# Ids of tile 0 read onto all partitions; picks of tiles 0 to 2 and folds of the weights in another order

## What was changed

The ids of tile 0 are also read, as 32-bit integers, straight from the input onto all 128 partitions (third on SyncE's queue, into a part of `cw` that is not in use yet); VectorE converts them to f16 and makes the one-hot tiles of tile 0 before it adds the two halves of the packed weights, where before it did so after them, from the spread copy. ScalarE no longer issues the spread of tile 0, and issues that of tile 1 behind its copies of the dense inputs. TensorE's picks of tile 0 stand after base products 12 and 16 in place of 17 and 21, and those of tile 2 one to two groups of `triples` earlier. VectorE places the second picks of tile 1 after the second `fold_within` and `fold_across`, not before them. The function `one_hots` itself is only moved up.

```diff
@@ -21,7 +21,7 @@
 PARTS = 3
 FIRST_HOT = 0
 
-PICKS_AT = [17, 21]
+PICKS_AT = [12, 16]
 
 
 STACK = [(0, 0, 0), (DENSE, 1, 0), (2 * DENSE, 2, 0), (64, 0, 1), (64 + DENSE, 1, 1), (96, 0, 2)]
@@ -204,6 +204,8 @@
         fold_kl = cw[:, :, :].rearrange("p s h -> p (s h)")[:, 0:2 * U0 * STRIPE].rearrange(
             "p (n x c) -> p n x c", n=2, x=U0)
 
+        ids_0 = cw[:, :, :].rearrange("p s h -> p (s h)")[:, 2 * U0 * STRIPE:2 * U0 * STRIPE + HOTS * P].bitcast(i32)
+
         cb_own_turned = uv_mem[:, 0:OWN_SLOTS * P]
         fold_uv = uv_mem[:, :].rearrange("p (n x c) -> p n x c", n=2, x=HALF - U0)
 
@@ -238,7 +240,7 @@
         s_ident0, s_ident, s_rows = sem("s_ident0"), sem("s_ident"), sem("s_rows")
         s_parts = sem("s_parts")
         s_ids_16, s_ids_d = sem("s_ids_16"), sem("s_ids_d")
-        s_row_no = sem("s_row_no")
+        s_row_no, s_ids_0 = sem("s_row_no"), sem("s_ids_0")
         s_packed = sem("s_packed")
         s_wz_added = sem("s_wz_added")
         s_ones = sem("s_ones")
@@ -304,6 +306,8 @@
         def _(sp):
             sp.dma_start(idx_all[:, :, :], ap["idx"]).then_inc(s_idx, 16)
             sp.dma_start(ids_i[:, :], ap["hot_ids"]).then_inc(s_ids, 16)
+            sp.dma_start(ids_0, ap["hot_ids"][0:1, :].partition_broadcast(P).rearrange("p a j -> p (a j)")
+                         ).then_inc(s_ids_0, 16)
             sp.dma_start(wpack_all, ap["wa"]).then_inc(s_pack, 16)
             sp.dma_start(wpack_t, ap["wb"]).then_inc(s_pack, 16)
             w2_half = [slice(i * HALF, (i + 1) * HALF) for i in range(2)]
@@ -375,6 +379,17 @@
 
         @block.vector
         def _(dve):
+            def one_hots(t):
+
+                dve.wait_ge(ids_ready[t % 2], 16 * (t // 2 + 1))
+                for i in range(2):
+                    wait(dve, rows_picked[i], hot_count(t - 1))
+
+                for c in range(HOT_CHUNKS):
+                    last = nc.vector.tensor_scalar(one_hot[0:HOT_P, c, :, :], ids_b[t % 2][0:HOT_P, :, 0:P],
+                                                   row_no[:, c:c + 1], None, ALU.is_equal)
+                last.then_inc(one_hot_ready, 1)
+
             nc.vector.memset(dense_s, 0.0).then_inc(s_parts, 1)
             for p in range(2):
                 last = nc.vector.memset(et[p][:, :, C_ONE:C_ONE + 1], 1.0)
@@ -404,6 +419,12 @@
                                     ).then_inc(s_parts, 1)
 
 
+            dve.wait_ge(s_ids_0, 16)
+            nc.vector.tensor_copy(ids_b[0][:, :, 0:P], ids_0.rearrange("p (j s) -> p j s", s=P)).then_inc(ids_ready[0], 16)
+            dve.wait_ge(s_row_no, 1)
+            one_hots(0)
+
+
             dve.wait_ge(s_pack, 32)
             nc.vector.tensor_tensor(wpack_all, wpack_all, wpack_t, ALU.add).then_inc(s_packed, 1)
 
@@ -475,17 +496,6 @@
                 last = nc.vector.tensor_tensor(o, o, term, ALU.add)
                 last.then_inc(s_fold, 1)
 
-            def one_hots(t):
-
-                dve.wait_ge(ids_ready[t % 2], 16 * (t // 2 + 1))
-                for i in range(2):
-                    wait(dve, rows_picked[i], hot_count(t - 1))
-
-                for c in range(HOT_CHUNKS):
-                    last = nc.vector.tensor_scalar(one_hot[0:HOT_P, c, :, :], ids_b[t % 2][0:HOT_P, :, 0:P],
-                                                   row_no[:, c:c + 1], None, ALU.is_equal)
-                last.then_inc(one_hot_ready, 1)
-
             def place_rows(t, i):
                 dve.wait_ge(rows_picked[i], hot_count(t))
                 fields = ROUNDS[i]
@@ -560,8 +570,6 @@
                     last = nc.vector.memset(prod[h][:, :, at:at + 1], 1.0)
             last.then_inc(s_prodc, 1)
 
-            dve.wait_ge(s_row_no, 1)
-            one_hots(0)
             dve.wait_ge(s_hot, 16)
             hot_rows = hot_n[0:HOT_P]
             for i in range(PARTS):
@@ -594,10 +602,10 @@
             fold_within(0)
             place_rows(1, 0)
             fold_across(0)
-            place_rows(1, 1)
             dve.wait_ge(s_fold, 1)
             fold_within(1)
             fold_across(1)
+            place_rows(1, 1)
             transposed(1, 0)
             products(1, 0, 0)
             transposed(1, 1)
@@ -647,13 +655,12 @@
 
             act.wait_ge(s_ident, 1)
             zero().then_inc(s_zero[0], 1)
-            act.wait_ge(s_ids_d, 16)
-            for t in range(2):
-                spread_ids(act, t)
             for i, ts in enumerate(DENSE_TURNS):
                 act.wait_ge(s_dn_ps, i + 1)
                 copy(dense_t[:, ts[0] * P:(ts[-1] + 1) * P],
                      dense_bank[i][0:STACK_ROWS, 0:len(ts) * P]).then_inc(s_dn_ev, 1)
+            act.wait_ge(s_ids_d, 16)
+            spread_ids(act, 1)
 
             act.wait_ge(s_own0, 1)
             for x in range(FIELDS):
@@ -933,13 +940,13 @@
                     last = nc.tensor.transpose(bank[:, j * P:(j + 1) * P], pieces[c][0], ident[:, :])
                 last.then_inc(s_cw_ps, 1)
             triples(1, GPH, 0)
+            pick_rows(2, 0)
             triples(1, GPH, 1)
-            pick_rows(2, 0)
             triples(1, GPH + 1, 0)
+            pick_rows(2, 1)
             pe.wait_ge(s_cw_ev, len(CW_TURNS))
             z2_part(0, 0, 10)
             triples(1, GPH + 1, 1)
-            pick_rows(2, 1)
             z2_part(0, 10, N_PIECES)
             z1_part(0)
 
```

## What the kernel has to compute

```python
e = stack([tbl_f[ids[:, f]] for f in range(26)], axis=1)    # 2048 x 26 x 32
x1 = einsum('bik,bjk,hij->bhk', e, e, W1) + b1              # 128 rows
x2 = einsum('bik,bjk,hij->bhk', x1, e, W2) + b2             # 128 rows
z = sum(concatenate([x1, x2], axis=1), axis=-1)             # 2048 x 256
h = concatenate([z, dense_ctx], axis=1)                     # 2048 x 272
h = maximum(h @ W_top1 + b_top1, 0)
h = maximum(h @ W_top2 + b_top2, 0)
y = h @ W_top3
```

## Baseline

| what | value |
|---|---|
| time, median of 3 runs | 502.64 us |
| profiled execution: its own time | 502.16 us |
| profiled execution: span | 500.4 us |
| TensorE matmul busy | 458.1 us (92%) |
| VectorE busy | 324.9 us (65%) |
| ScalarE busy | 358.4 us (72%) |
| GpSimd busy | 321.2 us (64%) |
| TensorE busy from 140 to 480 us | 340.00 of 340.00 us |
| TensorE busy from 0 to 120 us, ten us at a time | 2.56, 6.91, 7.74, 8.02, 5.17, 9.09, 4.15, 2.21, 6.78, 9.80, 10.00, 8.50 us |
| gathers on GpSimd | 320, mean 1001 ns, 0.30 us apart |

### Profiler output for the unedited kernel

One profiled execution on the slowest core, in us unless ns is written; L12 is line 12 of the kernel. 1 busy time (PEld: TensorE's weight loads), 2 busy tenths in 40 slices (PEclk: granted clock), 3 DMA queues, 4 the chain that ended last, 5 costly groups with the idle time before them and its releaser, 6 DMA issues.

```text
span 500.4 us, 12726 instructions
## 1 busy us (share of the span) xinstructions
PE 458.1 (92%) x4705; PEld 439.9 (88%) x4705; DVE 324.9 (65%) x1451; ACT 358.4 (72%) x888; POOL 321.2 (64%) x327
## 2 busy tenths in 40 slices
PE   2866917799999999999999999999999999999998
PEld 2545816799999999999999999999999999999997
DVE  5399889658757585857767575757575858564000
ACT  3746826765978777787868696969687778879643
POOL 6787887777777777777777777777777775000000
PEclk9987967899999999999999999999999999999999
DMA  8614000321011111111111111010111110000000
GB/s 291 196 24 156 11 11 13 110 45 34 14 30 22 22 32 20 32 20 33 19 34 18 35 16 35 16 36 15 30 23 22 31 21 15 7 3 6 5 5 3
DMA packets 30350, 18.90 MB, mean 38 GB/s; under 512 B 20768, under 2 KB 29136, under 8 KB 30160
## 3 DMA queue, kind: packets, MB, share of 16 engines
q1 hardware_dynamic: 18016, 11.22, 7.6%
q0 software_dynamic: 10240, 5.26, 6.5%
q10 hardware_dynamic: 2032, 1.60, 1.1%
HBM read 16.63 MB, written 0.03 MB: 33 GB/s over the span
## 4 chain that ended last, share of the span: by engine, by line
PE 83%; ACT 4%; DVE 4%; issue 0%; DVEq 0%
PE ps_t L825 39%; PE ps_z L852 20%; PE ps_s L838 7%; PE ps L887 5%; PE ps L877 3%; PE ps L878 3%; ACT tt L641 2%; PE ps L894 2%; ACT bd L641 2%; PE ps_z L862 1%; DVE et L506 1%; PE ps L875 1%; DVE one_hot L485 1%; PE ps_z L860 1%; DVE late L443 1%; PE ps_z L933 1%
## 5 line engine op out<-in xcount | busy, mean ns | idle before, releaser
L371 POOL DMA_INDIRECT gathered<-in_tbl,idx_all x320 | 320.5, 1001 | 99.7 <-issue 97.2
L641 ACT ACTIVATE tt<-ps_t 32x96 f32<-32x96 f32 (+4 forms) x592 | 233.1, 394 | 83.2 <-PE ps_t L825 75.5
L825 PE MATMUL ps_t<-bd,prod 128*109 128x108 f32 (+1 forms) x2048 | 216.0, 261 | 20.7 <-ACT bd L641 19.1
L825 PEld LDWEIGHTS ps_t<-bd,prod 128*109 128x109 f32 (+1 forms) x2048 | 205.3, 172 | 25.3 <-ACT bd L641 14.7
L852 PE MATMUL ps_z<-tt,cw 128*128 128x128 f32 x928 | 117.9, 277 | 0.7 <-ACT late L714 0.7
L852 PEld LDWEIGHTS ps_z<-tt,cw 128*128 128x128 f32 x928 | 109.6, 192 | 1.1 <-issue 1.1
L535 DVE TENSOR_TENSOR prod<-et,ps_e 128x16 f32<-128x16 f32 (+3 forms) x832 | 94.6, 192 | 0.0
L541 DVE TENSOR_TENSOR prod<-et,ps_e 128x256 f32<-128x256 f32 (+2 forms) x192 | 81.8, 480 | 1.1
L641 ACT ACTIVATE bd<-et 32x864 f32<-32x864 f32 x64 | 60.3, 942 | 11.5 <-DVE et L506 10.0
L494 DVE TENSOR_REDUCE gathered<-ps_s 128x96 f32<-128x288 f32 x32 | 14.6, 457 | 76.9 <-PE ps_s L838 62.7
L485 DVE TENSOR_SCALAR one_hot<-ids_b,row_no 125x768 bf16<-125x768 f16 x160 | 55.1, 416 | 7.9 <-DMA ids_b<-hot_ids 7.9
(11 more groups left out here) (108 smaller groups left out, 235.3 us busy)
## 6 DMA issues: line engine op xcount, KB each, us to landing
gathered<-in_tbl,idx_all POOLq DMA_INDIRECT x320
ids_b<-hot_ids SPq DMA_DIRECT2D x14, 192.0 KB
late<-tt SPq DMA_DIRECT2D x144, 6.5 KB
bd<-in_zeros SPq DMA_DIRECT2D x1, 1728.0 KB
bd<-in_w2t SPq DMA_DIRECT2D x2, 832.0 KB, 12.2
late<-in_wt ACTq DMA_DIRECT2D x2, 512.0 KB
tt<-in_hot SPq DMA_DIRECT2D x1, 960.0 KB, 12.0
gathered<-in_wa SPq DMA_DIRECT2D x1, 840.0 KB, 6.4
```

Of the source, the lines that this page charges most:

```text
L371: pool.indirect_dma_start(out=gathered[:, b, f * DIM:(f + 1) * DIM], out_offset=None, in_=tables[f], in_offset=bass.IndirectOffsetOnAxis(a ...
L641: return nc.scalar.activation(dst, src, ACT.Copy)
L825: last = nc.tensor.matmul(ps_t[n][0:ROWS[n], j * RW:j * RW + QUADS * COLS], prod[h][:, r - h * HR, BASE[n]:BASE[n] + ROWS[n]], bd[p][:, r, ...
```

## A guess before measuring

Only the first 125 us, where VectorE, GpSimd's gathers and TensorE wait for one another, could change. Tile 0 gains 3.2 us, reaching 5.5 us at tile 1, tile 2's mostly given back: 502.64 less 5.5 gives 497.1 us, range 494.3 to 499.8.

## Measured

Faster: a run takes 1.1% less time than it did.

The changed kernel takes 497.23 us (median of four runs, 496.40 to 497.69) against 502.51 us before (also of four): ratio 0.9892, 95% interval 0.9873 to 0.9911, so 5.3 us less. The profiled execution took 496.4 us, its span is 494.6 us (500.4 before).

The account below looks back on a forecast made before the run.

Parts of the forecast that it names:

- one of its two gains: Second transposes on VectorE: 3.2 us gained in tile 0, and 5.5 us in tile 1.
- TensorE is busy without a gap from 140 us on: TensorE, 140 to 480 us: no gaps, so the change can give or take only in the first 125 us.
- comparisons at 7 to 11 us and table parts from 17 to 25 us: VectorE, tile 0: 3.4 us of comparisons at about 7 to 11 us, table parts from about 17 to near 25 us.
- the way to a slower kernel: Start, tiles 0 to 3: 384 KB broadcast delays weights several us, gathers come later; ends at 504 us; slower had chance 0.04.
- Picks and placing in tile 0 come six to seven us earlier: Tile 0, TensorE and VectorE: picks and placing follow the earlier table parts by six to seven us.
- the base products end near 36 us: TensorE, tile 0: base products, no longer held up, end near 36 us.
- gather 20, the last of the tile, sets the second transpose at 37.7 us: Tile 0: gather starts at 34.85 us, landing estimated 2 us; transpose moves from 40.91 to about 37.7 us, gaining 3.2 us.
- In tile 1 the wait of 4.14 us falls away: VectorE, tile 1: with placing behind the 4.1 us folds, the 4.14 us wait for the second pick disappears.
- gather 40, the last of tile 1, sets the second transpose at 67.4 us: Tile 1: gather starts at 63.68 us; transpose moves from 72.93 to about 67.4 us, not 66 us, gaining 5.5 us.
- The folds, moved together, stall GpSimd: Tile 1: VectorE's folds, moved together, stall GpSimd a little longer.
- Earlier picks in tile 2 take away two waits of TensorE: Tile 2: second pick about 4 us earlier removes TensorE waits near 110 us, of 0.67 and 0.82 us.
- gather 80, the last of tile 3, takes most of it back: Tile 3: this gather holds the tile to about 5.8 us of gain, so most of tile 2's gain is given back.

## Looking back

### Why the prediction was right in its sum and wrong in its steps

The forecast time was met, in part by luck: one of its two gains did not come, and others that it had not counted made up for it. The main cause of the 5.3 us is one moved line: VectorE places the second picks of tile 1 after the second folds of the weights, and so no longer waits 4.14 us for TensorE with the folds still to do. With that move alone the kernel took 498.74 us (ratio to the kernel before 0.9904, against 0.9892 for the whole change); with that move alone taken back from the whole change it took 501.36 us (ratio 0.9989).

- **TensorE is busy without a gap from 140 us on, so a gain ahead of it carries to the end.** Right: the first pick of tile 3 starts 5.7 us earlier and the span ends 5.8 us earlier.
- **With the ids read directly, comparisons at 7 to 11 us and table parts from 17 to 25 us.** Right, to about 1 us: they ran at 8.14 to 11.7 us and at 16.10 to 24.0 us. The broadcast of the ids ahead of the weights, feared as the way to a slower kernel, did no harm that the trace shows: the sum of the packed weights ended at 13.6 instead of 12.4 us, and the base products still started at 13.65 instead of 14.16 us, as ScalarE's copies no longer stood behind its wait for the ids.
- **Picks and placing in tile 0 come six to seven us earlier, the base products end near 36 us, and gather 20, the last of the tile, sets the second transpose at 37.7 us, a gain of 3.2 us.** This step failed. The placings came only 3.8 and 3.7 us earlier. The transpose came at 37.19 us, near the forecast but not by the forecast limit: VectorE reached it there in its own list, without a wait for gather 20, which had started at 34.43 us. The base products ended at 41.9 us and ScalarE, busy with their copies, came to the block diagonal at 42.4 us, so the triples of tile 0 began 0.5 us later than before. The chain that held them: the table parts, now earlier, held two gathers for 3.08 us each; the first transpose waited 4.16 us for gather 13, the last that it needs; TensorE waited 4.96 us for VectorE's placing of the first pick; and nine base products stood behind that pick. The prediction looked only for the last gather of the tile and not for the thirteenth, which nothing had waited for in the kernel before. With the ids of tile 0 spread through memory again and its picks back behind base products 17 and 21, the rest as changed, the kernel took 497.35 us: the part in tile 0 gave nothing that can be measured. With the second pick of tile 0 behind all base products, and a 1728 KB transfer of zeros kept off the landing of gather 20, the triples of tile 0 did start at 42.09 us, 4.4 us earlier.
- **In tile 1 the wait of 4.14 us falls away, and gather 40, the last of tile 1, sets the second transpose at 67.4 us, a gain of 5.5 us.** The wait did fall away (the folds behind it took 4.3 us, not the 4.1 us of the forecast), but the size was off and the limit another: the transpose came at 69.24 us, 3.7 us earlier, and did not wait for a gather. As TensorE had gained nothing in tile 0, VectorE, ahead by 3.7 us, waited 3.87 us for the first pick of tile 1. The forecast limit appears once tile 0 really starts earlier: with the late second pick and the late transfer VectorE waits 2.89 us for gather 40, until 68.03 us.
- **The folds, moved together, stall GpSimd.** Right: gathers 39 and 40 took 2.47 and 4.21 us instead of 0.94 us (before, the folds held gathers 37 and 42, for 4.03 and 3.60 us), beside folds that read both their inputs from SBUF. The Trainium skill, "SBUF — State Buffer", section "Who interferes with whom", has it that a VectorE instruction with two SBUF inputs contends with a GpSimd instruction that reads SBUF; the trace agrees, with gather 40 at 4.21 us.
- **Earlier picks in tile 2 take away two waits of TensorE, of 0.67 and 0.82 us, and gather 80, the last of tile 3, takes most of it back as it holds that tile to 5.8 us of gain.** Half right: the wait of 0.82 us went, that of 0.67 us stayed at 0.55 us. VectorE did wait 3.09 us for gather 80, and its second transpose of tile 3 came only 2.9 us earlier (120.01 for 122.87 us), but TensorE did not feel it: it stayed busy from 110 to 140 us. With the picks of tile 2 alone put back the kernel took 496.36 us, so their worth is below what the runs can tell.
- **What the sum left out:** in the stretch from the first triples of tile 1 to their second half the kernel before had the granted clock at 0.50 for two spells of about 3 us and the changed kernel for one of 4.2 us, at the start; the mean clock was 0.86 instead of 0.81 and the stretch 0.9 us shorter. TensorE had idled 9.32 us ahead of it instead of 13.64 us. That the shorter idling spared the second spell is not shown: with the one moved line alone, after 9.69 us of idling, it was there too.

So the forecast of 497.1 us met 497.23 us by luck, as errors cancelled. In the profiled executions, 5.8 us apart, 3.2 us expected from tile 0 did not come (it lost 0.5 us), while tile 1 gave 4.2 us where the sum had 2.3, and 2.1 us more came behind it (0.9, 0.2 and 1.0 us) where the sum had almost nothing.

### What to carry to other kernels

Where an engine waits for another and has independent work just behind the wait, swap the two: the swap is worth about the smaller of the wait and the work (here 4.1 us; the one moved line alone gave 4.3 us by the medians and 4.8 us by the ratio), and it asks for no new data path. Work that is made ready earlier gives nothing while something else stands in front of its user in that user's own order; follow the chain through every engine's list, and for each half of the data, before a gain is counted. And a transfer or an operation that moves earlier falls on what happens there: list what it will then overlap.

### What the runs showed of the hardware

- Gathers issued by GpSimd took 3.08 us instead of 0.94 us beside VectorE's casts and subtractions of 125x1920, and up to 4.21 us beside additions with both inputs in SBUF; moving VectorE's work moves these stalls to other gathers, not away.
- VectorE could use a gather 2.4 us after its start on quiet DMA engines (34.62 to 37.03 us), and only 6.7 us after it (34.38 to 41.10 us) while a plain transfer of 1728 KB was under way.
- TensorE's granted clock fell to 0.50 (1.2 GHz) while it idled ahead of tile 1 and stayed there for the first 3.0 us of work after 13.64 us of idling, for the first 4.2 us after 9.32 us; this made no difference to how far the work had come 13.4 us on. A second fall to 0.50 for about 3 us, late in the same work, made it 0.9 us longer (16.41 for 15.54 us). It was there in the runs with 9.69, 12.68, 13.64 and 13.68 us of idling ahead and absent in those with 9.32 to 9.55 us; what decides it is not shown.
